# Graph network kernel: VectorE's score work put ahead of the additions, TensorE's softmax transposes ahead of the expansions

### What does this kernel compute?

```python
# third layer (called t2 in the kernel)
scores = jnp.einsum('ehd,ehd->eh', Q[dst], K[src]) * SCALE
attn_max = jnp.zeros((n, H), scores.dtype).at[dst].max(scores)
w = jnp.exp(scores - attn_max[dst])
attn_sum = jnp.zeros((n, H), w.dtype).at[dst].add(w)
w = w / (attn_sum[dst] + 1e-08)
msg = V[src] * w[:, :, None]
out = jnp.zeros((n, H, D), msg.dtype).at[dst].add(msg)
...
# fourth layer (t3)
e = jax.nn.leaky_relu(s1[:, src] + s2[:, dst], ALPHA)
seg_max = jax.vmap(lambda x: jax.ops.segment_max(x, dst, num_segments=N))(e)
ex = jnp.exp(e - seg_max[:, dst])
denom = jax.vmap(lambda x: jax.ops.segment_sum(x, dst, num_segments=N))(ex)
attn = ex / denom[:, dst]
msg = attn[:, :, None] * Wh[:, src]
out = jax.vmap(lambda m: jax.ops.segment_sum(m, dst, num_segments=N))(msg)
```

### What was edited?

In step k VectorE now scores group k before it rescales `acc` and adds group k-6, and the softmax scans come ahead of those additions too. TensorE now makes the softmax's transposes and the spreading of the factors right after its sums, and expands group k+1 behind them. No instruction is added or removed; the waits are the same.

```diff
--- before.py
+++ after.py
@@ -1240,8 +1240,6 @@
                                         need(pe, added, NA * 2, it, (k - LAG) * 2 + i // 2 - free_after(g, i // 2))
                                     nc.tensor.matmul(product(g, i // 2), oh[:, g % 4, i, :], rows[:, g, i, front:wide],
                                                      start=i % 2 == 0, stop=i % 2 == 1).then_inc(summed, 1)
-                            if exists(it, k + 1):
-                                expand(it, k + 1)
                             if c4 == 0 and softmax_of_last:
                                 pe.wait_ge(ends_made, it * 2 + (s + 1))
                                 for j in range(2):
@@ -1258,6 +1256,8 @@
                                 nc.tensor.matmul(to, here, factor[:, :], start=False, stop=True).then_inc(factors_spread, 1)
                                 pe.wait_ge(prob_made, it * 2 + (s + 1))
                                 nc.tensor.transpose(pB[:, 3 * P:4 * P], prob[:, :], ident[:, :]).then_inc(probs_turned, 1)
+                            if exists(it, k + 1):
+                                expand(it, k + 1)
 
                         pe.wait_ge(blank, 5)
                         steps(pe, work)
@@ -1357,22 +1357,6 @@
                             at = s % 2
                             if exists(it, k + 1):
                                 compare(it, k + 1)
-                            if exists(it, k - LAG):
-                                own = owners(dve, own_d, it, k - LAG, NT, GA, NA * GA)
-                                if (k - LAG) % 4 == 0:
-                                    r = (k - LAG) // 4
-                                    dve.wait_ge(factors_spread, it * 2 + (r + 1))
-                                    need(dve, added, NA * 2, it, (k - LAG) * 2)
-                                    a = acc[:, bass.ds(own[0], 1), :].rearrange("p t (h d) -> p (t h) d", h=H)
-                                    v.tensor_tensor(a, a, pB[:, 2 * P:2 * P + H].unsqueeze(2).to_broadcast([NP, H, HB]),
-                                                    ALU.mult).then_inc(rescaled, 1)
-                                    dve.wait_ge(rescaled, it * 2 + (r + 1))
-                                for pair in range(2):
-                                    n = (k - LAG) * 2 + pair
-                                    dve.wait_ge(summed, it * (NA * GA) + (2 * n + 2))
-                                    need(dve, added, NA * 2, it, n)
-                                    a = acc[:, bass.ds(own[2 * pair], 1), :]
-                                    v.tensor_tensor(a, a, product(k - LAG, pair).unsqueeze(1), ALU.add).then_inc(added, 1)
                             if c4 == 0 and exists(it, k - 4):
                                 dve.wait_ge(level_made, it * 2 + (s + 1))
                                 if slope is not None:
@@ -1414,6 +1398,22 @@
                                 else:
                                     v.tensor_tensor(to, rows[:, slot, :, 0:front], e, ALU.add).then_inc(multiplied, 1)
                                     v.tensor_copy(idx[:, slot, :], src_idx[:, tiles(it, k + NA)]).then_inc(idx_made, 1)
+                            if exists(it, k - LAG):
+                                own = owners(dve, own_d, it, k - LAG, NT, GA, NA * GA)
+                                if (k - LAG) % 4 == 0:
+                                    r = (k - LAG) // 4
+                                    dve.wait_ge(factors_spread, it * 2 + (r + 1))
+                                    need(dve, added, NA * 2, it, (k - LAG) * 2)
+                                    a = acc[:, bass.ds(own[0], 1), :].rearrange("p t (h d) -> p (t h) d", h=H)
+                                    v.tensor_tensor(a, a, pB[:, 2 * P:2 * P + H].unsqueeze(2).to_broadcast([NP, H, HB]),
+                                                    ALU.mult).then_inc(rescaled, 1)
+                                    dve.wait_ge(rescaled, it * 2 + (r + 1))
+                                for pair in range(2):
+                                    n = (k - LAG) * 2 + pair
+                                    dve.wait_ge(summed, it * (NA * GA) + (2 * n + 2))
+                                    need(dve, added, NA * 2, it, n)
+                                    a = acc[:, bass.ds(own[2 * pair], 1), :]
+                                    v.tensor_tensor(a, a, product(k - LAG, pair).unsqueeze(1), ALU.add).then_inc(added, 1)
                             if c4 == 0 and exists(it, k - 4):
                                 dve.wait_ge(ends_turned, it * 2 + (s + 1))
                                 chain(it, s)
```

### What did one profiled run look like?

How to read it: one execution, slowest core, us unless ns; L and a number is a source line. 1 busy time by engine, 2 the same in 40 slices (tenths; PEclk the granted TensorE clock), 3 DMA queues, 4 the chain that set the end, 5 groups by cost and what they waited for, 6 DMA issues and landing times. The chain is left out here.

```text
span 4127.5 us, 49305 instructions
## 1 busy us (share of the span) xinstructions
PE 2556.8 (62%) x8908; PEld 1845.8 (45%) x8909; DVE 2110.7 (51%) x4813; ACT 1042.6 (25%) x2703; POOL 2223.2 (54%) x1878
## 2 busy tenths in 40 slices
PE   1666666666095555548666666666483677776765
PEld 0444444444033433325444444444372466565653
DVE  5444444444433443342777777776625445545455
ACT  0422222222030000002222232222464232333322
POOL 1388888888207777751555555553000655566561
PEclk9966666666597777778888888888797655556565
DMA  6377777776563333343655555554000544344443
GB/s 200 64 103 102 102 103 102 103 102 91 149 264 101 104 105 104 104 79 125 186 169 167 164 173 170 173 170 119 21 0 27 145 117 115 112 121 113 121 114 64
DMA packets 268682, 492.02 MB, mean 119 GB/s; under 512 B 50195, under 2 KB 157293, under 8 KB 265310
## 3 DMA queue, kind: packets, MB, share of 16 engines
q0 software_dynamic: 149504, 310.86, 35.7%
q1 hardware_dynamic: 117534, 179.30, 13.4%
q10 hardware_dynamic: 1600, 1.40, 0.1%
HBM read 373.88 MB, written 117.50 MB: 119 GB/s over the span
## 5 line engine op out<-in xcount | busy, mean ns | idle before, releaser
L993 POOL DMA_INDIRECT partial<-msg,idx x464 | 751.1, 1619 | 238.8 <-ACT msg L975 112.4
L1202 POOL DMA_INDIRECT t3rows<-wh_table,t3idx x464 | 511.4, 1102 | 571.6 <-DVE t3idx L1428 244.7
L1202 POOL DMA_INDIRECT t2rows<-kv_table,t2idx x464 | 493.9, 1065 | 517.7 <-PE t2pM L1241 218.4
L1046 POOL DMA_INDIRECT g1msg<-rel_table,g1idx x464 | 441.1, 951 | 324.4 <-DVE g1idx L1083 183.3
L1059 PE MATMUL g1pM<-g1msg,g1oh 128*128 128x256 f32 x928 | 334.4, 523 | 269.6 <-DMA g1msg<-rel_table,g1idx 236.0
L1241 PE MATMUL t3pM<-t3rows,t3oh 128*128 128x264 f32 x928 | 409.9, 616 | 122.9 <-DVE t3rows L1425 122.9
L956 PE MATMUL pE<-table,join 128*128 x928 | 393.3, 590 | 108.6 <-ACT join L969 105.0
L1241 PE MATMUL t2pM<-t2rows,t2oh 128*128 128x264 f32 x928 | 315.9, 498 | 182.4 <-DVE t2rows L1425 182.4
L1059 PEld LDWEIGHTS g1pM<-g1msg,g1oh 128*128 128x128 f32 x928 | 229.9, 259 | 374.2 <-issue 205.5
L1241 PEld LDWEIGHTS t3pM<-t3rows,t3oh 128*128 128x128 f32 x928 | 270.4, 305 | 208.0 <-issue 100.4
L956 PEld LDWEIGHTS pE<-table,join 128*128 128x128 f32 x928 | 224.9, 284 | 236.3 <-issue 215.7
(11 more groups left out here) (337 smaller groups left out, 4053.3 us busy)
## 6 DMA issues: line engine op xcount, KB each, us to landing
bs<-src_seq SPq DMA_DIRECT2D x116, 256.0 KB
t2bl<-ldst_seq SPq DMA_DIRECT2D x116, 256.0 KB, 5.7
t3bl<-ldst_seq SPq DMA_DIRECT2D x116, 256.0 KB, 4.0
rel_table<-ry SPq DMA_DIRECT2D x26, 1024.0 KB
partial<-acc SPq DMA_DIRECT2D x4, 3328.0 KB
part<-partial SPq DMA_DIRECT2D x4, 3200.0 KB
partial<-msg,idx POOLq DMA_INDIRECT x464, 4.2
g1msg<-rel_table,g1idx POOLq DMA_INDIRECT x464
```

Source lines behind the costliest of these rows:

```text
L993: nc.gpsimd.indirect_dma_start(partial, bass.IndirectOffsetOnAxis(ap=idx[:, q % R0, i:i + 1], axis=0), msg[:, q % R0, i, :], None, compute ...
L1046: nc.gpsimd.indirect_dma_start(msg[:, q, i, :], None, rel_table, bass.IndirectOffsetOnAxis(ap=idx[:, q, i:i + 1], axis=0)).then_inc(filled ...
L1202: nc.gpsimd.indirect_dma_start(rows[:, k, i, :], None, table_of, bass.IndirectOffsetOnAxis(ap=idx[:, k, i:i + 1], axis=0)).then_inc(gather ...
```

### What were the times without the change?

| | |
|---|---|
| time, median of 3 runs | 4141.3 us (4129.93 to 4142.9) |
| profiled execution | 4129.24 us, span 4127.5 us |
| TensorE (PE) matmul busy in the span | 2556.8 us (62%) |
| VectorE (DVE) busy | 2110.7 us (51%) |
| GpSimd (POOL) busy | 2223.2 us (54%) |
| 1900 to 2600 us, in t2: PE / DVE / POOL busy, granted clock | 446.48 / 477.56 / 353.66 us, 0.86 |
| 3300 to 4000 us, in t3: PE / DVE / POOL busy, granted clock | 513.25 / 357.12 / 415.82 us, 0.60 |

### Did it help?

The edit saved 6.1% of the run time.

| | before | changed |
|---|---|---|
| time, median of 4 runs | 4138.48 us (4129.93 to 4142.9) | 3888.18 us (3877.3 to 3892.17) |
| profiled span | 4127.5 us | 3890.5 us |
| t2, from its first scan to its last (28 rounds) | 911.2 us, 32.54 us a round | 764.9 us, 27.32 us a round |
| t3, likewise | 827.4 us, 29.55 us a round | 733.0 us, 26.18 us a round |

The ratio is 0.9393, with an interval of 0.9367 to 0.942. The profiled span is 237 us shorter: t2 and t3 together give 241 us (146 and 94), and all the rest of the kernel took 4 us more.

A forecast was written before the change was run, and what follows sets the result against it. In both attention stages no engine is full; a loop sets the pace, with VectorE waiting for TensorE's sums. Savings in t2 and t3 gave 4141 - 130 - 110 = about 3900 us, range 3820 to 4010 us.

The forecast's parts named there:

- in t2 the score covers the sums: In t2, 2.4 us of score work moves into VectorE's wait for the sums, saving 4.5 us a round, 130 us.
- not all of the wait comes back: In t2, waits are 8.6 us a round (249 us); expansion and gathers get less room, so only 4.5 is counted.
- in t3 the gain is in the softmax steps: In t3, 1.6 us for each of two softmax steps, 0.3 for each other: 3.8 us a round, 110 us.
- TensorE's transposes ahead of the expansion shorten the wait for the probabilities: In t3's softmax steps, transposes no longer stand behind the expansion, which shortens the 1.5 us wait for the probabilities.
- the granted clock does not fall: TensorE will be more evenly occupied, which was expected not to lower its granted clock; no size given.
- The feared case: Expansions and gathers late for the earlier score, softmax steps about 1 us longer each: about 4190 us; slower given 0.04.

### Why was the prediction right?

It put the kernel at 3900 us (3820 to 4010); it took 3888.18 us, 0.9393 of the kernel before (0.9367 to 0.942).

**The main cause.** In both attention stages VectorE stood still for TensorE's sums just after it had weighted their input, while work that needs nothing of them lay behind in its program. The change puts that work into the wait. VectorE's busy time in t2 is 654.6 us before and 654.7 after; its idle time ahead of the additions falls from 238.7 to 24.2 us there, and from 330.4 to 211.5 us in t3. With VectorE's new order alone the kernel took 3941.4 us, against 4142.41 us for the kernel before on the same chip; with TensorE's new order alone it took 4165.62 us, slower than before. Below, a round is four steps, and the softmax work is what VectorE does for a round's maxima: two scans in the step with k % 4 = 0, and in the one with k % 4 = 1 three instructions that end in the gap (the distance of each score from its maximum).

**Step: in t2 the score covers the sums, 4.5 us a round or about 130 us.** The mechanism held; that the number came near is in part luck. The stage is 5.2 us a round or 146 us shorter. With the softmax work ahead of the additions and the score behind them, a t2 round takes 31.88 us, near the 32.54 of before, so the score is the part that t2 cannot do without. But with the score ahead and the softmax work behind, it takes 29.30: that is 3.2 us a round for the score (and TensorE's new order), not 4.5. The additions then wait only 30.3 us, but 72.3 us of waiting stand ahead of the score. The other 2.0 us a round came with the softmax work ahead as well (27.32 us), to which the prediction gave nothing in t2; and 3.6 of the 5.2 us lie in the two softmax steps, where it counted all steps alike.

**Step: not all of the wait comes back, as gathers and expansions have less room.** Held, and somewhat too cautious: 214.5 us of waiting left the additions of t2 and 68.4 came back elsewhere (24.1 ahead of the weighting, 35.6 ahead of the score, 8.7 ahead of the scans). The prediction left 119 of 249 us unrecovered.

**Step: in t3 the gain is in the softmax steps, 3.8 us a round or 110 us.** The cause held; the size was 3.4 us a round, 94 us. With the softmax work ahead and the score behind, a t3 round takes 25.41 us; with the score ahead and the softmax work behind, 28.88; with both ahead 26.18, and before, 29.55. So the score of 0.20 us is not only worth nothing there: moving it cost 0.8 us a round. The prediction had 1.6 us for each of the two softmax steps and 0.3 for each of the others; measured were 1.1 and 1.5, and 0.2 and 0.7. What it did not count in t3 is the score's wait for gathered rows, up from 2.3 to 37.8 us.

**Step: TensorE's transposes ahead of the expansion shorten the wait for the probabilities.** The wait is shorter either way, but it shortens the kernel only together with the other half. Next to VectorE's new order it saves about 50 us (3941.4 against 3888.18 us, from two sets of runs; 0.951 against 0.9393 of the kernel before): the weighting waits 27.3 and 29.0 us in t2 and t3 for the probabilities, against 72.7 and 70.0 us with the expansion first. Alone it cuts that wait in t3 from 44.5 to 28.7 us, and yet the kernel takes 0.6% longer (0.43 to 0.77%), as t2 lost 1.7 us a round where its matmuls ran at the lower clock.

**Step: the granted clock does not fall.** Held: 0.85 in t2 both times, and 0.68 instead of 0.60 in t3. The reason given, that TensorE is more evenly occupied, is not shown: its busy share of t2 rose from 63% to 73% and the clock stayed. Part of t3's gain goes with the rise. Rounds of t3 at the same granted clock were 1.5 us shorter at 0.65 (28.61 to 27.07) and 2.8 us at 0.55 (30.41 to 27.59), against 3.4 us in the mean; so the order gives about half to four fifths of it and the rest goes with the clock. The groups are small, 4 to 11 rounds, and no run held the clock fixed, so this split is rough. That the order matters at one clock is firmer: at 0.70 a t3 round took 25.5 to 25.7 us with the softmax work ahead and 28.88 us with it behind.

**What did not happen.** The feared case, late expansions and gathers that eat the gain, shows as 36.9 us of waiting ahead of t2's score and 37.8 us ahead of t3's, far less than what the additions gave back. Its price of 4190 us does not follow from its own terms either: 1 us more in each of two softmax steps, for 29 rounds of two stages, is 116 us, or about 4257 us.

### What carries over to other kernels?

When an engine waits for the result of what it has just handed over, look in its own program for work that needs nothing of it and put that first. As a first estimate, take the smaller of the wait and that work, step by step, and less a part for waits that come back: in t2 that was about a third of the wait removed (68.4 of 214.5 us). Look at both engines of such a loop together: the reorder of the second was worth 50 us with the first and cost 0.6% alone. Where stages differ in the work that moves (2.4 us of score in one, 0.20 in the other), undo one piece at a time, since it can carry the gain in one stage and cost time in the next. Here a kernel with the score ahead in t2 and behind in t3 would by these rounds save another 22 us (0.77 us in 28 rounds); it was not run.

### What was not expected of the hardware?

With TensorE's new order alone, the eight matmuls that make the sums took 3.73 us in the t2 step with k % 4 = 3, in each of the 27 rounds measured, against 2.04 us in the kernel before, though the instructions are the same. The granted clock shows 0.57 over one of these bursts (0.50 and 1.00 stand for the two levels), and over t2 it fell from 0.85 to 0.78. That is where this kernel lost 1.7 us a round. TensorE had been idle for 2.62 us ahead of them, but that pause alone is not the reason: behind the same pause in the same step the matmuls took 2.04 us in 13 rounds of the kernel before, and with the softmax work ahead and the score behind they took 2.04 us in 12 rounds and 2.87 to 3.60 us in 15. What decides it stays open. The order of a program's instructions can move the clock that they run at: over t2 it was 0.78, 0.82, 0.85, 0.86 or 0.89 in kernels that differ in nothing else.
